# Cross-attention in a perceiver layer: grouping TensorE's work by batch, alternating VectorE's copies and maxima, and another way to set up

## What was changed

TensorE's order of stage 1 is built from periods, one for each batch: the scores of two steps, the weighing of the values of two batches before, the turning of keys or queries or outputs, then two transposes of probabilities. The keys are turned two or three batches ahead. VectorE does masked copy, maximum, masked copy, maximum. The last rows go by four DMAs to one partition of each quarter of `V_last`, which VectorE spreads by shuffles and multiplies by the mask in the first four periods. The constants of the later stages are made behind the transposes of period 2. ScalarE issues the DMAs of the mask and of the last rows. Long lines and small moves are left out below.

```diff
 
             last_rows = sb1("last_rows", [P, D])
-            last_tiles = sb1("last_tiles", [TB, T, D])
             K_last = sb1("K_last", [P, B])
-            V_last = sb1("V_last", [P, TB, T, NQ * DK])
+            V_last = sb1("V_last", [P, B, NQ * DK])
...
 
                 load_x(sp, 0, 0)
                 load_ctx(sp, 0, 0)
-                sp.dma_start(last_rows[:, :], ctx[:, S - 1, :]).then_inc(last_in, 16)
-                sp.dma_start(last_tiles[:, :, :], ctx.rearrange("(t j) s c -> j t s c", j=TB)[:, :, S - 1, :]).then_inc(last_in, 16)
-                sp.dma_start(fm[0:L, :], fmask).then_inc(setup_in, 16)
                 load_x(sp, 0, 1)
-                for q in range(1, HQ):
-                    sp.dma_start(fm[L * q:L * q + L, :], fmask).then_inc(mask_in, 16)
-                for k in range(1, TB // 2):
+                load_ctx(sp, 0, 1)
+                sp.wait_ge(vlast_zero, 1)
+                for q in range(HQ):
+                    sp.dma_start(V_last[L * q:L * q + 1, :, :].rearrange("p b (g c) -> p b g c", g=NQ),
+                                 ctx[:, S - 1, :].rearrange("b (g q c) -> q b g c", g=NQ, q=HQ)[q:q + 1]).then_inc(vlast_in, 16)
+                for k in range(2, TB // 2):
                     load_ctx(sp, 0, k)
...
+                def constants():
+
+                    pe.wait_ge(kt_sb, HB + 1)
+                    pe.wait_ge(dve_set2, 8)
+                    pe.wait_ge(w2_in, 16 * 8)
+                    pe.matmul(MISC[:, 0:L], turn_l[:, :, :].rearrange("p q l -> p (q l)"), lag_p[:, :], start=True, stop=True)
+                    pe.transpose(MISC[:, 64:67], brow[:, :], ident[0:3, 0:3])
+                    pe.wait_ge(b1_in, 16)
+                    pe.transpose(MISC[:, 96:96 + NE * FH], b1_rows[:, :], ident[0:NE * FH, 0:NE * FH]).then_inc(pe_set2, 1)
+
+                def output_bias():
+
+                    pe.wait_ge(dve_set2, 10)
+                    pe.wait_ge(dve_set3, 1)
+                    pe.matmul(MISC[:, 128:128 + D], bcol[:, 2:3].to_broadcast([P, P]), W["o"][:, :], start=True, stop=False)
+                    pe.matmul(MISC[:, 128:128 + D], ones_row[:, :], bo_row[:, :], start=False, stop=True).then_inc(pe_set2, 1)
+
+                def period(t, i, fresh, final):
+
+                    h, p = i // HB, i % HB
+                    m = 2 * t + h
+                    scores(t, 2 * i + 1, first=fresh and i == 0)
+                    if not (final and i == NP1 - 1):
+                        scores(*moved(t, 2 * i + 2, STEPS))
+                    if not (fresh and i < 2):
+                        tt, j = moved(t, i - 2, TB)
+                        weigh_values(tt, j, first=fresh and i == 2)
+                    if p == 0:
+                        pe.wait_ge(kt_sb, HB * m + 2)
+                        if not (final and h == 1):
+                            turn_queries(*((t, 1) if h == 0 else (t + 1, 0)))
+                        turn_keys(t, i, (2,))
+                    if p == 1:
+                        pe.wait_ge(kt_sb, HB * m + 3)
+                        if not (final and h == 1):
+                            pe.wait_ge(qt_sb, m + 2)
+                            turn_keys(t, i, (2, 3))
+                        else:
+                            turn_keys(t, i, (2,))
+                    if p == 2 and not (fresh and h == 0):
+                        turn_out(*((t, 0) if h == 1 else (t - 1, 1)), final=final and h == 1)
+                    if p == 3 and not (final and h == 1):
+                        pe.wait_ge(kt_sb, HB * m + 5)
+                        if fresh and h == 0:
+                            pe.wait_ge(dve_set2, 11)
+                        else:
+                            pe.wait_ge(o_r, m)
+                        turn_keys(t, i, (2,))
+                    if not (fresh and i == 0):
+                        tt, n = moved(t, 2 * i - 1, STEPS)
+                        turn_probs(tt, n, first=fresh and i == 1)
+                    turn_probs(t, 2 * i, first=fresh and i == 0)
+                    if fresh and i == 2:
+                        constants()
+                        output_bias()
...
                 def steps(t, fresh, final):
-                    for s in range(STEPS):
-                        scores(t, s, first=fresh and s < 2)
-                        if s % HSTEPS in (0, 3, 4, 7):
-                            if s // 2 + 1 < TB:
-                                turn_keys(t, s // 2 + 1)
-                            elif not final:
-                                turn_keys(t + 1, 0)
-                        if s == 1:
-                            turn_queries(t, 1)
-                        if s == 9 and not final:
-                            turn_queries(t + 1, 0)
-                        lagging(t, s)
+                    for i in range(NP1):
+                        period(t, i, fresh, final)
...
-                pe.transpose(MISC2[:, 128:128 + B], last_rows[:, :], ident[:, :]).then_inc(klast_ps, 1)
+                turn_queries(0, 0)
+                turn_keys(0, 0, (0,))
+
...
-
-                for r in range(2):
-                    for i in range(2):
-                        if r == 1:
...
-                        o.then_inc(vlast_ps, 1)
...
+                pe.wait_ge(qt_sb, 1)
+                pe.wait_ge(kt_sb, 1)
+                turn_keys(0, 1, (0,))
+                scores(0, 0, first=True)
...
                 pe.wait_ge(dve_set, 7)
...
                 run_tiles(steps, pe)
...
+                def keep_keys(t, j, ahead):
+
+                    if not isinstance(t, int) or TB * t + j + ahead[-1] < B:
+                        act.wait_ge(kt_ps, TB * t + j + ahead[-1] + 1)
+                        for a, n in enumerate(ahead):
+                            jj = moved(t, j + n, TB)[1]
+                            act.activation(Kt[:, jj, 0:KT * P], MISC[:, KT * P * a:KT * P * (a + 1)], ACT.Copy).then_inc(kt_sb, 1)
...
+                def period(t, i, fresh, final):
+
+                    h, p = i // HB, i % HB
+                    more = not (final and h == 1)
+                    exponentials(t, 2 * i + 1, first=fresh)
+                    if p == 1 and not (fresh and h == 0):
+                        keep_sums(*((t, 0) if h == 1 else (t - 1, 1)))
+                    if not (final and i == NP1 - 1):
+                        exponentials(*moved(t, 2 * i + 2, STEPS), first=fresh and i < NP1 - 1)
+                    if p == 0:
+                        keep_keys(t, i, (2,))
+                        if more:
+                            keep_queries(*((t, 1) if h == 0 else (t + 1, 0)), first=fresh and h == 0)
+                    if p == 1:
+                        keep_keys(t, i, (2, 3) if more else (2,))
+                    if p == 3 and more:
+                        keep_keys(t, i, (2,))
...
+                act.dma_start(fm[0:L, :], fmask).then_inc(setup_in, 16)
+                act.dma_start(last_rows[:, :], ctx[:, S - 1, :]).then_inc(last_in, 16)
+                for q in range(1, HQ):
+                    act.dma_start(fm[L * q:L * q + L, :], fmask).then_inc(mask_in, 16)
...
+                act.wait_ge(consts, 1)
+                act.activation(warm[:, :], neg_half[:, :], ACT.Exp)
+                act.wait_ge(kt_ps, 1)
+                keep_queries(0, 0, first=True)
+                keep_keys(0, 0, (0,))
+                keep_keys(0, 1, (0,))
+                exponentials(0, 0, first=True)
                 run_tiles(steps, act)
...
+                def spread_last(c):
+
+                    dve.wait_ge(vlast_in, 16 * HQ)
+                    v = V_last[:, VC * c:VC * c + VC, :].rearrange("p b c -> p (b c)")
+                    dve.stream_shuffle(v, v, [0] * 32).then_inc(vlast_set, 1)
+
+                def mask_of_last(c):
+
+                    v = V_last[:, VC * c:VC * c + VC, :].rearrange("p b c -> p (b c)")
+                    dve.wait_ge(vlast_set, 2 * c + 1)
+                    dve.tensor_scalar(v, v, mask_last, None, ALU.mult).then_inc(vlast_set, 1)
+
+                def constants():
+
+                    dve.wait_ge(pe_set2, 1)
+                    dve.tensor_copy(decay[:, :, :], MISC[:, 0:L].unsqueeze(1).to_broadcast([P, HB * NQ, L])).then_inc(dve_set2, 1)
+                    dve.tensor_copy(bcol[:, :], MISC[:, 64:67]).then_inc(dve_set2, 1)
+                    dve.tensor_copy(b1c[:, :], MISC[:, 96:96 + NE * FH]).then_inc(dve_set3, 1)
+                    dve.wait_ge(pool_set3, 2)
+                    dve.tensor_copy(iota_f[:, :], iota_i[:, :]).then_inc(dve_set3, 1)
+                    dve.wait_ge(pe_set2, 2)
+                    dve.tensor_copy(out_bias[:, :], MISC[:, 128:128 + D]).then_inc(dve_set2, 1)
+
+                def period(t, i, fresh, final):
+
+                    h, p = i // HB, i % HB
+                    if not final and p == 0:
+                        norm_stats(t + 1, h)
+                    if not (fresh and i < 2):
```

(181 more changed lines are left out.)

17 lines of the change are left out of this document (removed).

## What the kernel has to compute

```python
def xattn(queries, keys, values, mask):       # stage 1: 128 batches, L=32, S=257, 16 heads of 8
    scores = jnp.einsum('blhe,bshe->bhls', q, k)
    A = jax.nn.softmax(scale * scores, axis=-1)
    A = A * mask                              # mask (32, 257), the same for all
    return jnp.einsum('bhls,bshd->blhd', A, v)
...
x = x + xattn(layernorm(x), ctx, ctx, fmask)  # stage 1
x = x + attn(layernorm(x))                    # stage 2: causal self-attention with a decay
x = x + ffn(layernorm(x))                     # stage 3: 8 experts, top 2
```

## The kernel as it stood

| | |
|---|---|
| time, median of 3 runs | 1021.4 us |
| lowest and highest | 1014.03 and 1029.77 us |
| the profiled execution | 1029.34 us |
| its span | 1027.6 us |
| TensorE busy over the span | 914.0 us (89%) |
| VectorE busy | 844.6 us (82%) |
| ScalarE busy | 673.7 us (66%) |
| GpSimd busy | 433.5 us (42%) |
| score products (L391), 1024 instructions | 191.9 us |
| transposes of probabilities (L405), 1024 instructions | 168.5 us |
| maxima (L596), 256 instructions | 176.3 us |
| masked copies (L604), 256 instructions | 176.4 us |
| exponentials (L528), 512 instructions | 238.8 us |

### Its profile

How to read it: one execution, slowest core, us unless ns; L and a number is a source line. 1 busy time by engine, 2 the same in 40 slices (tenths; PEclk the granted TensorE clock), 3 DMA queues, 4 the chain that set the end, 5 groups by cost and what they waited for, 6 DMA issues and landing times. The chain is left out here.

```text
span 1027.6 us, 25837 instructions
## 1 busy us (share of the span) xinstructions
PE 914.0 (89%) x7563; PEld 694.0 (68%) x7563; DVE 844.6 (82%) x2151; ACT 673.7 (66%) x2104; POOL 433.5 (42%) x466
## 2 busy tenths in 40 slices
PE   6999999999999999999668888887998898888982
PEld 1556666666666666666468888886887887778872
DVE  3456888888888888888668878876699999999995
ACT  2445777777777777677467666664677767777674
POOL 2011212222212222211145444443477878778786
PEclk9999999999999999999879989989999999999997
DMA  3021111111111111113100000000000000000000
GB/s 110 11 64 29 47 42 37 46 45 37 46 45 34 46 46 36 46 46 105 51 0 1 0 0 0 0 1 1 1 6 5 9 6 5 10 5 10 5 6 15
DMA packets 31948, 27.11 MB, mean 26 GB/s; under 512 B 3092, under 2 KB 31664, under 8 KB 31920
## 3 DMA queue, kind: packets, MB, share of 16 engines
q1 hardware_dynamic: 31920, 26.77, 8.9%
HBM read 24.66 MB, written 2.10 MB: 26 GB/s over the span
## 5 line engine op out<-in xcount | busy, mean ns | idle before, releaser
L528 ACT ACTIVATE E<-SC,neg_max 128x257 f32<-128x257 f32 x512 | 238.8, 472 | 120.6 <-DVE neg_max L596 117.3
L596 DVE TENSOR_REDUCE neg_max<-SC 128x2 f32<-128x514 f32 x256 | 176.3, 689 | 44.7 <-PE SC L391 39.6
L391 PE MATMUL SC<-Kt,Qbd 32*128 32x257 f32 x1024 | 191.9, 452 | 8.7 <-ACT Kt L511 7.2
L604 DVE TENSOR_TENSOR Et<-ETP,mask_T 128x512 f32<-128x512 f32 x256 | 176.4, 689 | 18.0 <-PE ETP L405 11.9
L405 PE MATMUL ETP<-ident,E 128*128 128x128 f32 x1024 | 168.5, 290 | 0.7 <-ACT E L528 0.7
L1333 PE MATMUL PO<-W,hid 128*128 128x128 f32 x1024 | 138.2, 278 | 18.8 <-ACT hid L1374 18.8
L1333 PEld LDWEIGHTS PO<-W,hid 128*128 128x128 f32 x1024 | 131.4, 192 | 29.0 <-issue 21.6
L1398 ACT ACTIVATE Y<-Z,zb,zs 128x128 f32<-128x128 f32 x256 | 111.0, 485 | 60.1 <-DVE zb L1553 60.1
L405 PEld LDWEIGHTS ETP<-ident,E 128*128 128x128 f32 x1024 | 122.3, 147 | 36.5 <-issue 28.7
L1322 PE MATMUL PH<-xT,W 128*128 128x256 f32 x512 | 135.1, 387 | 0.5 <-ACT xT L1366 0.5
L391 PEld LDWEIGHTS SC<-Kt,Qbd 32*128 32x128 f32 x1024 | 81.7, 194 | 59.9 <-issue 44.4
(11 more groups left out here) (156 smaller groups left out, 1514.4 us busy)
## 6 DMA issues: line engine op xcount, KB each, us to landing
V<-in_ctx_dram SPq DMA_DIRECT2D x64, 256.0 KB, 2.7
xh<-in_x_dram SPq DMA_DIRECT2D x32, 64.0 KB, 2.2
X<-in_x_dram SPq DMA_DIRECT2D x32, 64.0 KB
out_dram<-Xo SPq DMA_DIRECT2D x64, 32.0 KB, 1.5
W<-in_L_ffn_w_dram SPq DMA_DIRECT2D x1, 1024.0 KB
W<-in_L_ffn_w_dram SPq DMA_DIRECT2D x2, 512.0 KB
b2r<-in_L_ffn_b_dram SPq DMA_DIRECT2D x1, 512.0 KB
gr<-in_L_ffn_ln_g_dram SPq DMA_DIRECT2D x1, 512.0 KB
```

The source lines that it names most:

```text
L391: i = pe.matmul(SC[s % 2][:, u, 0:S], Qbd[r, h, j % HB, :, :].rearrange("p q l -> p (q l)"), Kt[r, j, 0:S], start=True, stop=True)
L528: i = act.activation(E[:, h, u0 + u, :], SC[s % 2][:, u, 0:S], ACT.Exp, bias=neg_max[:, s % 2, u:u + 1], accum_out=den[:, h, u0 + u:u0 + u ...
L596: dve.tensor_reduce(neg_max[:, s % 2, :], SC[s % 2][:, :, 0:S], AX.X, ALU.max, negate=True).then_inc(max_sb, 1)
L604: dve.tensor_tensor(Et[:, s % 4, :, :, :].rearrange("p u k c -> p (u k c)"), ETP[s % 2][:, :], mask_T[:, :, :, :].rearrange("p u k c -> p ...
```

## On the chip

Run time went up by 5.9%.

The changed kernel takes 1082.42 us (median of 10 runs, 1075.37 to 1088.07) against 1024.17 us for the kernel before in the same series: a ratio of 1.0588, with a 95% interval of 1.0543 to 1.0634. It is slower by 58 us. A ratio with an interval is of fast runs alone, those no more than 1.5% above the fastest of the same kernel, while medians are of all runs.

The account below looks back on a forecast made before the run. The prediction took TensorE to bound the cross-attention stage, with VectorE next. Gains of 11 us at the start and 19 us from TensorE's order made 30 us, so 1021 becomes 991 us, range 967 to 1013 us.

Parts of the forecast that it names:

- The stage and its bound: Cross-attention stage, 200 to 300 us: TensorE sets the pace, busy 98.16 of 100 us; VectorE would be the next bound.
- The prologue: Before the first scores: four DMAs and VectorE passes replace TensorE's spreading of last rows; first score near 14 us, 11 us counted.
- The order of TensorE: Cross-attention stage: neighbouring score groups and fewer changes of work save 0.15 us per batch, 19 us over 128 batches.
- the sum: Whole kernel: both gains, at the start and in TensorE's grouping, remove 30 us, so 1021 becomes 991 us.
- VectorE's extras: Passes added to VectorE inside the loop for the last context rows; it has room, since TensorE starts at half pace.
- The way to the other side: Cross-attention periods: VectorE and TensorE wait for each other 0.1 us per batch, giving 1023 us; chance of slower 0.05.

## Looking back

### Why the prediction was wrong

**Main cause of the measured outcome.** The change moved VectorE's statistics of the next tile's x from the third batch of each half of a tile to the head of the first, and the load that brings this x is issued only behind a wait for a weighing of the period before. VectorE runs its instructions in program order, so it stood idle for 65.6 us in 29 waits (2.6 us in one wait in the kernel before) with masked copies and maxima queued behind, and TensorE fell to its half clock after most of the stalls (granted clock 0.88 to 0.90 between 200 and 400 us, 1.00 in the kernel before). With the loads issued early and nothing else altered the changed kernel took 1003.03 instead of 1082.42 us; with the statistics alone put back in the third period it took 998.69 us; and the kernel before with the statistics alone moved to the first step of each half took 1211.35 us in its fastest run, instead of 1025.39 us.

**The stage and its bound.** It was predicted that TensorE sets the pace of stage 1 with 98.16 of 100 us busy, and that VectorE comes next. The busy shares were read rightly, but the conclusion was too simple. With the x loads early, TensorE is busy only 89.54 of the same 100 us and the pace doesn't move (1020 against 1016 matmuls). VectorE is at 87.01 us there, and the rest of its time goes in waits for TensorE of 0.4 us on average. That neither is busy all the time at an unchanged pace says that the waits between them count, but no run shows which of them.

**The prologue, predicted as 11 us.** The mechanism, an earlier first score, was right, and the term looks too small. The first scores came at 10.43 us, where 14 us was the estimate and 27.64 us the time before. With the wait for x taken away the last weighing of stage 1 came 27.5 us earlier than in the kernel before (476.0 against 503.5 us; by the medians of the runs the kernel with early loads was 22 us faster than the kernel before, as the profiled execution of the latter, 1029.34 us, lay above its median). What goes beyond the earlier start goes with TensorE's clock: in the kernel before its groups ran at half pace until about 93 us, in the kernel with early loads the first scores at full pace start at 25.93 us, with slower stretches after. By 100 us, 11 batches were weighed before and 18 with early loads, and 7 batches at 3.47 us are 24 us. No run had the new prologue without the new order, so how these 24 us divide between earlier start, clock and order is not shown.

**The order of TensorE, predicted as 19 us.** Once the stage was under way this term was worth next to nothing. The saving in TensorE's own work is real and twice what was predicted: 98.16 less 89.54 us over 28.8 batches is 0.30 us per batch. Two score groups in a row take 1.06 us from start to the next kind of work (199.58 to 200.64 us), where each took 0.64 us alone. But hardly any of it reached the time: from 100 us to the last weighing the kernel before took 3.45 us per batch (117 batches) and the kernel with early loads 3.42 us (110 batches). With ScalarE's copies of the keys placed ahead of its second exponentials, on top of the early loads, TensorE's wait for the keys went away and the time was 999.97 us, 0.9772 of the kernel before against 0.9792 without this edit, with intervals that overlap (0.9708 to 0.9837, 0.9741 to 0.9842). What ring of VectorE and TensorE holds the pace near 3.4 us was not isolated. So it is luck that the 30 us of the sum (11 and 19) look like the 22 and 30 us by which the two kernels without the stall, loads early or statistics put back, beat the kernel before.

**The step that failed.** The sum, 11 us for the prologue and 19 us for the order, had no term for the x loads: it put VectorE's wait for them at nothing, without a reason. The prediction took VectorE's extras as work that only has to fit in, and never asked when each input of a moved instruction arrives. The diff has it: the three `norm` calls go from `s % HSTEPS == 4` to `p == 0`, and nothing in it alters SyncE's sequence of loads inside the tiles. An estimate could have been made from the page of before, with 2.2 us from issue to landing for x, twice per tile: about 2 us times 30 is 60 us. The trace of the changed kernel shows 65.6 us of waits: 27 of 1.9 us each, one of 10.0 us in the second tile, where the load stood behind 16 other issues of SyncE, and 4.8 us for the very first load. What the half clock would add could not be had from that page.

**The way to the other side.** The prediction named a tighter coupling of TensorE and VectorE, 0.1 us per batch, for 1023 us. The time did end on that side, but by another mechanism and further. The stage 1 of the changed kernel ends 80.9 us later than with the loads early (556.9 less 476.0), and VectorE waits 60.5 us longer for x (65.6 less 5.1). So even if every such wait delayed the stage by its whole length, 20.4 us are left to TensorE's stretches at half pace; how the 80.9 us really divide was not measured.

### What to carry to other kernels

When a diff moves an instruction that reads a DMA's data, put three times side by side before adding up any busy time: when the load is issued (and what its queue waits for ahead of it), when it lands, and when the instruction now stands in its engine's order. A load of 2.3 us costs nothing with 6 us of lead and all of itself with none (VectorE waited 2.38 us for a load issued just as it was wanted), and everything behind it in the engine's program order waits too. The Trainium skill says the same in "DMA: Bandwidth & Descriptors", section "Rules for kernel authors": issue the DMA early, compute, and wait on its semaphore late; the runs agree, 1082.42 us with the wait right behind the issue and 1003.03 us with the issue early.

A stall of one or two microseconds can cost more than itself where TensorE has no slack: 85.6 us of waits in the kernel before, with the statistics moved, went with 186 us or more of time. Look at the granted clock of the stretch and at the length of one kind of group before and after the stall.

### What the runs showed of the hardware

In the kernel before, TensorE was busy in all of the 40 us between 60 and 100 us, and still its groups of scores took 1.23 us until they fell to 0.70 us at about 93 us, 65 us after the first scores. A window and TensorE's timeline of the kernel before:

```profile
60.00:100.00 40.00, 40.00 (x269) 24.20 (x268) 23.71 (x48) 18.58 (x71) 5.99 (x10) 1.00 0.21 57
```

```profile
88.30 1.23 PE L391 MATMUL SC<-Kt,Qbd 32*128 32x257 f32 x4
...
94.09 0.70 PE L391 MATMUL SC<-Kt,Qbd 32*128 32x257 f32 x4
```

The granted clock in the profile's rows reads 1.00 in that stretch, so the lengths and not this column show the half pace there. With the changed order, in which the first groups are followed by gaps of 1 to 4 us, full pace was seen by 26 us, with stretches at half pace again after it (1.91 us for eight transposes at 34.96 us). What makes the difference was not tested.

A wait for x twice in a tile had a very different price in the two kernels. In the changed kernel, where TensorE has less work per batch, waits of 1.9 us went with some 80 us in all, at a granted clock of 0.88 to 0.90 between 200 and 400 us. In the kernel before, with TensorE at 98%, the same placement of the statistics gave waits of 2.9 us and cost 186 us in the fastest run, with a granted clock down to 0.65 in the traced one. That the slack of TensorE makes the difference is my reading; no run varied it alone.
